# Attention on 32x32 tiles: the keys' low part in two rounds, on either side of the value block

### What is the reference?

```python
h = layernorm(x) * (1 + ca) + sa
Q, K, V = (per head) h @ Wq + bq, h @ Wk + bk, h @ Wv + bv
E = (rel_sinusoidal_enc(T, D) @ Wpos + bpos).reshape(2 * T - 1, H, dh)
scores_K = einsum('bhqd,bhkd->bhqk', Q, K)
scores_E = rel_to_abs(einsum('bhqd,rhd->bhqr', Q, E))
att = softmax((scores_K + scores_E) / sqrt(dh))
O = einsum('bhqk,bhkd->bhqd', att, V)
x = x + ga * (O @ Wo + bo)
```

### What does the change do?

The keys' low part, until now 8 matmuls on 64x32 tiles at the end of a pair's scores, becomes two rounds of 8 matmuls on 32x32 tiles, on row groups 0 and 2 and then on 1 and 3. The value block of the next pair is issued between the rounds, and its matmuls go by row group (1, 3, 0, 2) instead of by column group. A new semaphore makes the second round wait until the first has been written, since both add to the same places. The first value block is issued ahead of the loop, so the order of blocks and strips stays.

```diff
--- before.py
+++ after.py
@@ -579,6 +579,7 @@
     v_in = [sem("v_in0"), sem("v_in1")]
     stat_ready = sem("stat_ready")
     s_ready = sem("s_ready")
+    low_begun = sem("low_begun")
     neg_ready = sem("neg_ready")
     shift_ready = sem("shift_ready")
     exp_done = sem("exp_done")
@@ -773,7 +774,7 @@
 
         @block.tensor
         def _(pe):
-            def scores(hp, step, n, slot, half, sets):
+            def scores(hp, step, n, slot, half, sets, block):
 
                 def strips(u, stat, moving, start, stop):
                     for g in range(G):
@@ -790,13 +791,20 @@
                         strips(u, lambda g: stat_e[:, slot, 2 * half + u, ql, BG * g:BG * g + BG],
                                lambda g: e_shift[hp][:, el, at:at + T], i == 0, False)
                     strips(u, lambda g: stat_k[:, slot, 2 * half + u, g], lambda g: k_rep[hp][:, 0, g], False, False)
-                for g in range(G):
-                    for u in (0, 1):
-                        high = slice(u * BG * DH, (u + 1) * BG * DH)
-                        last_ = nc.tensor.matmul(s_ps[32 * g:32 * g + 32, half, u],
-                                                 stat_k[high, slot, 2 * half + u, g], k_rep[hp][high, 1, g],
-                                                 start=False, stop=True, skip_group_check=True)
-                last_.then_inc(s_ready, 1)
+                def low_round(second, stop):
+                    for g in range(G):
+                        for u in (0, 1):
+                            rows = slice((2 * u + second) * KB, (2 * u + second + 1) * KB)
+                            last_ = nc.tensor.matmul(s_ps[32 * g:32 * g + 32, half, u],
+                                                     stat_k[rows, slot, 2 * half + u, g], k_rep[hp][rows, 1, g],
+                                                     start=False, stop=stop, skip_group_check=True)
+                    return last_
+
+                low_round(0, False).then_inc(low_begun, 1)
+                block()
+                pe.wait_ge(low_begun, n // 2 + 1)
+                alone(pe, passage_pe)
+                low_round(1, True).then_inc(s_ready, 1)
 
             def values_begin(n):
 
@@ -806,16 +814,30 @@
 
             def values(vb, buf, c):
 
-                for bl in range(BG):
-                    for g in range(G):
-                        rows = slice(KB * g, KB * g + KB)
+                for g in (1, 3, 0, 2):
+                    rows = slice(KB * g, KB * g + KB)
+                    for bl in range(BG):
                         last_ = nc.tensor.matmul(o_ps[32 * bl:32 * bl + 32, g, 0:CH * R], vq[vb][rows, bl, c],
                                                  pt[buf][rows, :, c * KB + bl * R:c * KB + bl * R + R],
                                                  start=(c == 0), stop=(c == NC - 1), skip_group_check=True)
                 if c == NC - 1:
                     last_.then_inc(pv_done, 1)
 
+            def block(pair):
+                i, n = pair % PAIRS, pair // PAIRS
+                cp, hp, hh = n % NCH, n // NCH % 2, n // (2 * NCH)
+                if i < LAG:
+                    values(1 - hp, cp, NC - LAG + i)
+                    return
+                if i == LAG:
+                    if cp:
+                        pe.wait_ge(v_in[hp], 16 * G * (hh + 1))
+                        alone(pe, passage_pe)
+                    values_begin(n)
+                values(hp if cp else 1 - hp, 1 - cp, i - LAG)
+
             pe.wait_ge(fill_ready, FILLS)
+            block(0)
             for hh in range(H // 2):
                 for hp in (0, 1):
                     pe.wait_ge(head_in[hp], 16 * LOADS * (hh + 1))
@@ -823,19 +845,11 @@
                     alone(pe, passage_pe)
                     for cp in range(NCH):
                         for i in range(PAIRS):
-                            if i < LAG:
-                                values(1 - hp, cp, NC - LAG + i)
-                            else:
-                                if i == LAG:
-                                    if cp:
-                                        pe.wait_ge(v_in[hp], 16 * G * (hh + 1))
-                                        alone(pe, passage_pe)
-                                    values_begin(hh * (2 * NCH) + (hp * NCH + cp))
-                                values(hp if cp else 1 - hp, 1 - cp, i - LAG)
                             sets = hh * (4 * NCH * SETS) + (hp * NCH * SETS + cp * SETS + i // 2 + 1) * 2
-                            scores(hp, cp * CH + 2 * i, hh * (2 * S) + (hp * S + cp * CH + 2 * i), i // 2 % 2, i % 2, sets)
-            for c in range(NC - LAG, NC):
-                values(1, 0, c)
+                            pair = hh * (2 * HP) + (hp * HP + cp * PAIRS + i)
+                            scores(hp, cp * CH + 2 * i, 2 * pair, i // 2 % 2, i % 2, sets, lambda: block(pair + 1))
+            for i in range(1, LAG):
+                block(H * HP + i)
             values_begin(LAST)
             for c in range(NC):
                 values(1, 1, c)
```

### What does the profiler show before the change?

How to read it: one execution, slowest core, us unless ns; L and a number is a source line. 1 busy time by engine, 2 the same in 40 slices (tenths; PEclk the granted TensorE clock), 3 DMA queues, 4 the chain that set the end, 5 groups by cost and what they waited for, 6 DMA issues and landing times. The chain is left out here.

```text
span 2191.3 us, 95992 instructions
## 1 busy us (share of the span) xinstructions
PE 2093.7 (96%) x41952; PEld 1003.6 (46%) x41968; DVE 1712.2 (78%) x2219; ACT 1109.0 (51%) x2095; POOL 1028.2 (47%) x1339
## 2 busy tenths in 40 slices
PE   7995999999999999999999999999997499999998
PEld 4562333333333333333333333333333266666665
DVE  5774888888888888888888888888885577777775
ACT  3563555555555555555555555555553244444444
POOL 2332666666666666666666666666662000000000
PEclk9997999999999999999999999999999699999999
DMA  5778121232322323123221232212100422222320
GB/s 156 233 238 175 23 51 24 47 48 39 53 24 48 47 38 54 24 48 47 39 53 24 48 48 41 51 24 48 24 14 15 144 68 82 82 82 78 84 86 32
DMA packets 313227, 141.48 MB, mean 65 GB/s; under 512 B 213764, under 2 KB 298372, under 8 KB 312756
## 3 DMA queue, kind: packets, MB, share of 16 engines
q1 hardware_dynamic: 294676, 118.47, 26.3%
q10 hardware_dynamic: 18208, 17.68, 2.7%
HBM read 91.44 MB, written 44.66 MB: 62 GB/s over the span
## 5 line engine op out<-in xcount | busy, mean ns | idle before, releaser
L780 PE MATMUL s_ps<-e_shift,stat_e 128*32 128x512 f16 x12288 | 848.8, 382 | 3.0 <-POOL stat_e L684 3.0
L746 DVE TENSOR_REDUCE neg_max<-s_ps 128x2 f32<-128x1024 f32 x512 | 627.1, 1225 | 246.7 <-PE s_ps L796 246.2
L680 POOL TENSOR_TENSOR stat_k<-q_rep,mask_b 128x128 f16<-128x128 f16 x1024 | 479.0, 499 | 512.4 <-PE s_ps L796 506.6
L712 ACT ACTIVATE probs<-s_ps,shift 128x512 f32<-128x512 f32 x1024 | 647.5, 683 | 48.6 <-ACT shift L708 1.5
L752 DVE STREAM_TRANSPOSE pt<-probs 128x1024 f32<-128x1024 f32 x513 | 633.2, 1234 | 0.0
L684 POOL TENSOR_TENSOR stat_e<-q_shift,mask_r 128x1024 f16<-128x1024 f16 x256 | 484.8, 1894 | 0.0
L780 PEld LDWEIGHTS s_ps<-e_shift,stat_e 128*32 128x32 f16 x12288 | 281.4, 96 | 438.5 <-issue 201.0
L812 PE MATMUL o_ps<-pt,vq 32*32 32x256 f32 x16992 | 393.9, 388 | 26.1 <-DVE pt L741 22.4
L708 ACT ACTIVATE shift<-neg_max 128x2 f32<-128x2 f32 x512 | 104.2, 204 | 617.0 <-DVE neg_max L746 617.0
L780 PE MATMUL s_ps<-k_rep,stat_k 128*32 128x512 f16 x4096 | 398.4, 379 | 0.0
L1049 POOL TENSOR_TENSOR rstd<-vare,half 128x4 f32<-128x4 f32 x16 | 16.1, 1006 | 427.9 <-DVE vare L1091 427.9
(11 more groups left out here) (156 smaller groups left out, 1853.2 us busy)
## 6 DMA issues: line engine op xcount, KB each, us to landing
k_rep<-qk_scratch SPq DMA_DIRECT2D x62, 256.0 KB, 5.2
qk_scratch<-qk SPq DMA_DIRECT2D x96, 128.0 KB
x_in<-in_x SPq DMA_DIRECT2D x19, 512.0 KB, 6.0
o_scratch<-o_acc SPq DMA_DIRECT2D x68, 128.0 KB, 3.6
v_scratch<-v_sb SPq DMA_DIRECT2D x16, 512.0 KB
vq<-v_scratch SPq DMA_DIRECT2D x64, 128.0 KB, 4.4
inv<-inv_scratch SPq DMA_DIRECT2D x32, 256.0 KB
pv<-o_scratch SPq DMA_DIRECT2D x32, 256.0 KB
```

What stands on the lines that cost most here:

```text
L680: last_ = nc.gpsimd.tensor_tensor(stat_k[:, slot, u], q, m, ALU.mult)
L712: nc.scalar.activation(probs[:, pp, u * T:(u + 1) * T], s_ps[:, pp, u], ACT.Exp, bias=shift[:, pp, u:u + 1], scale=SOFT).then_inc(exp_done, 1)
L746: nc.vector.tensor_reduce(neg_max[:, pp], s_ps[:, pp], AX.X, ALU.max, negate=True)\
L780: last_ = nc.tensor.matmul(s_ps[32 * g:32 * g + 32, half, u], stat(g), moving(g), start=start, stop=stop, skip_group_check=True)
```

### How fast was the old version?

| what | value |
|---|---|
| median of 3 runs | 2197.94 us (2192.51 to 2659.79) |
| the profiled execution's own time | 2193.11 us |
| its span | 2191.3 us |
| TensorE busy | 2093.7 us (96%), 41952 matmuls |
| VectorE busy | 1712.2 us (78%) |
| ScalarE busy | 1109.0 us (51%) |
| GpSimd busy | 1028.2 us (47%) |
| 210 to 1600 us: TensorE, VectorE, ScalarE, GpSimd busy of 1390 us | 1389.49, 1161.13, 741.51, 905.19 us |
| granted TensorE clock in that stretch | 1.00 |

### What was predicted before the run?

TensorE was taken to bound the attention; low part and values would take 0.88 instead of 1.00 us per pair, and 0.12 x 512 = 61 us gained gives 2140 us, range 2105 to 2275.

### Faster or slower?

Slower: a run takes 1.0% more time than it did.

The changed kernel takes 2217.44 us (2215.89 to 2219.12) against 2197.57 us in the same comparison: a ratio of 1.0105, 95% interval 1.009 to 1.0119. The ratio is of fast runs alone; one run of the kernel before, at 2659.79 us, was slow and is not in it. The changed kernel is 1% slower where 2.6% faster was forecast. The profiled execution took 2219.12 us, its span is 2217.3 us (26.0 us more than before, the medians differ by 19.9 us); TensorE is busy for 2112.6 us with 46048 matmuls, 4096 more than before, which is eight for each of 512 pairs.

A forecast was written before the change was run, and what follows sets the result against it.

The forecast's parts named there:

- TensorE bounds the attention: Attention, 210 to 1600 us: TensorE busy without a gap, a pair every 2.85 us, so the pair's change counts 512 times.
- One drain of three goes: Between strips: low part and values get one tile size, so one of three array drains at tile size changes goes.
- The forecast's way to slower: f32 values and f16 low rounds do not overlap: a third of a us more per pair, 2367 us; slower overall 0.28.
- VectorE and ScalarE stay hidden: Maximum to first exponential: 2.4 us, within a pair of 2.73 us, some 0.3 us to spare.
- The wait for the first round is hidden: Before the second low round: the first is over by 0.33 us plus a semaphore, so its wait should be hidden.
- The second round ends at 0.88 us: Stretch outside the strips: 0.66 + 0.22 = 0.88 us instead of 1.00, 0.12 us less per pair, 61 us in all.
- the start: Second low round, row groups 1 and 3: follows their values, which finish near 0.24 + 0.42 = 0.66 us.
- the tail: Behind the second round's start, before the next strips: 0.22 us of stream, a strip round.

### Why was the prediction wrong?

The main cause of the measured outcome, no gain: TensorE had no more than 32 matmuls in flight, and the change puts 48 into one stretch without a drain, where the kernel before had 32 values by themselves and 8 low matmuls by themselves (an f32 value matmul counts as two, its two passes). Counted from the first round's first, the 33rd, which is the first pass of the thirteenth value matmul, starts 27 ns after the end of the first low matmul, 0.41 us after that one's start instead of about 0.23, when its tile was free. The second round is released the same way: its second matmul, the 42nd, starts 27 to 28 ns after the end of the 10th. So what the missing drain gave is given back: the last matmul outside the strips starts 0.72 us after the first one, where it was 0.70 us before, and the strips follow 0.31 us later, as before (0.30); strip to strip it is 1.338 us against 1.314. With the first round cut from 8 to 4 matmuls the late value matmul became the 15th instead of the 13th, at the same 0.41 us, as counting to 32 says. How much faster the kernel would be without the limit no run shows.

Step by step:

- TensorE bounds the attention, so a pair's change counts 512 times: right. The median pair went from 2.849 to 2.873 us, and that makes 12.3 of the 22.35 us by which the attention grew.
- One drain of three goes because both parts now have one tile size, and f16 and f32 matmuls run side by side: right. The values begin 0.03 us after the first round. The forecast's way to slower, a drain at each change of type, did not happen; that 2217 us lies inside the stated range of 2105 to 2275 us is therefore luck.
- VectorE and ScalarE stay hidden though the scores end just before the next strips: right. 0.3 us to spare was said, the profiled pair has 0.54 us.
- The wait for the first round is hidden: right. With the separate instruction behind the wait taken out, the second round's first matmul came at 0.50 us instead of 0.59, the other seven did not move, and the pair stayed at 2.873 us. With the values moved behind both rounds the wait is open, and the kernel takes 2511.58 us.
- The second round ends at 0.88 us, 0.12 us sooner than the 1.00 us before: wrong, and this is the step that failed. Counted from the first round's first matmul to the next strips, it measured 1.03 us. The 0.88 was a start of the second round at 0.66 us and 0.22 us behind it; its last start came at 0.72 us, and 0.31 us went by behind that. So 0.06 of the 0.15 us missing lie in the start and 0.09 in the tail.
- The start: the sum let each row group run on its own, bounded only by the issue of its matmuls and by their columns passing. The second round's eight matmuls, put at 0.66 us, began 0.59 to 0.72 us after the first round's first. The 0.66 came so near partly by luck: groups 1 and 3 made their last start at 0.31 us, and as a tile takes a next matmul some 0.23 us after a start, they were free from about 0.54 us (an estimate from these two); the first matmul of the round came at 0.59 us, behind its wait, and the others were held by the count to 0.67 us and later. Row group 2's values, issued last, were taken to end before the second round, and their last pass began at 0.70 us. It fits the count that leaving out one of the two rounds, half of the low work, gives 2.847 us a pair either way, the same as with the whole low part on 64x32 tiles: 40 matmuls are then still in one stretch.
- The tail was mis-sized, and of the two errors it is the larger. The sum gave the second round 0.22 us of stream behind its start. From the last start of a stage to the first of the next tile size it takes 0.30 to 0.32 us in every stage of both kernels. The sum had split the 0.33 us of the low part into 0.11 us of issue, the spread of its loads, and 0.22 us of stream; but its eight matmuls all begin within 24 ns, so nearly all of it is tail. With 0.31 us behind its own 0.66 the sum would have given 0.97 us, some 15 us of gain in place of 61 (an estimate from these numbers); the limit took that too.
- No term of the sum was for irregular pairs. They cost 10.1 us more than before in the profiled executions. Kernels with 41952 matmuls had 3.1 to 4.8 us of it, those with 44000 or more 7.0 to 15.8 us, one profile each. They lie at the same places: counted from 0.04 us above the median and without the first pair, all 6 before and 19 of 23 after fall two to five pairs after the start of a head, the other 4 after 21 or 22 pairs. Why is open: the waits show no releaser, and it was not tried by itself.

The Trainium skill, "TensorEngine Tiling (Array Packing)", Key Properties, says that changing the tiling mode drains TensorE; the trace agrees, with 0.30 to 0.32 us from the last start to the next mode's first, against 0.22 us between strips of one mode. "TensorE: Matmul & The Clock Gate" of the Trainium skill, in "Architectural detail: the array is 16× 32×32, not 1× 128×128", gives TensorE a queue of 64 that is a partial reorder window; 32 matmuls with their 32 loads would be 64, which fits the count found here, but that loads hold places in it was not shown by a run of its own, and the waiting matmul's own load had begun as a 33rd. The Trainium skill's "TensorE: Matmul & The Clock Gate", "The mechanism", says that matmuls start in strict order; the measurement differs: with the values whose tiles the first round holds issued first, values on a free row group began 0.08 us after the first round, 0.15 us ahead of held ones issued before them.

### What carries over to other kernels?

Before putting two stages of 32x32 tiles side by side, count the matmuls that would be in flight (an f32 one twice): beyond 32, the next waits until the oldest has ended, some 0.41 us after it began at 512 f16 columns, free tile or not. Price a change of tile size by the time from the last start to the first start of the next size, not by the spread of the loads: here that was 0.31 us, and reading it as 0.22 us was the larger part of the miss. And when an experiment comes out as forecast, look in the trace whether the matmul that was to be late is the one that was: with the values whose tiles the first round holds issued first, the kernel took 2309.43 us, as a wrong theory had forecast, while the late values were those of another row group than that theory said.

### What did the runs show of the hardware?

The limit of 32, and how sharp it is: 26 to 28 ns from the end of the first low matmul to the start of the one that waits for it, in more than 500 pairs of each of six kernels, ends as the profile models them (the changed one, and those with values by column, the instruction behind the wait taken out, no second round, the values whose tiles are held issued first, half of the first round), with 12 or 14 value matmuls ahead as the count asks. Places come free in order: the 38th matmul waits for the 6th (half of the first round), the 41st for the 9th (both rounds ahead of the values), the 42nd for the 10th (the changed kernel), by 27 or 28 ns in the median. A low matmul recorded as 0.384 us long keeps its place for all of that, though its tile takes a next one 0.226 us after its start. A matmul held by its tile until 0.23 us did not hold one on another row group that was issued later, which began at 0.08 us. Two things stay open: what an order with fewer than 32 in flight would bring was not tried, and the tiles of single value matmuls are inferred from order and time, since the records don't name them.
